# Expert slots of a mixture layer: tiles turned two slots ahead, down products two slots behind

## What was changed

TensorE turns tile i+2 in slot i, into one of two PSUM banks (6 and 7), and the copy goes to one of three buffers instead of two. The down products of slot u run in iteration u+2 instead of u+1, from one of three input buffers. VectorE scales the result and copies the next down weights in the order that follows from it. The first two tiles are turned ahead of the loop, the third as its first step.

```diff
@@ -212,8 +212,8 @@
     xr0 = mv0 + NK * NSLOT // 2
     xring = arena[:, xr0:xr0 + XR * (D + TOPK)].rearrange("p (b c) -> p b c", b=XR)
     places = rtab[:, 0, :].bitcast(F16).rearrange("p (k c) -> p k c", k=NK)
-    xt = hT[:, 0:2 * 128].rearrange("p (b t) -> p b t", b=2)
-    obuf = hT[:, 256:256 + OR * D].rearrange("p (b d) -> p b d", b=OR)
+    xt = hT[:, 0:3 * 128].rearrange("p (b t) -> p b t", b=3)
+    obuf = hT[:, 384:384 + OR * D].rearrange("p (b d) -> p b d", b=OR)
     number = sb("number", [128, TOPK, TT])
     column = sb("column", [128, 128])
     choice = sb("choice", [128, NSLOT, TOPK])
@@ -263,6 +263,7 @@
     pflat = probs[:, :, :, :].rearrange("p a h t -> p (a h t)")
     sgb = [pflat[0:MR, i * CH:(i + 1) * CH] for i in (0, 1)]
     atb = [pflat[0:MR, i * CH:(i + 1) * CH] for i in (2, 3)]
+    atb.append(hT[0:MR, 384 + OR * D:384 + OR * D + CH])
     wdown = rec[:, :, :].rearrange("p a (k d) -> p a k d", k=MC)
     wcur = pflat[:, 4 * CH:4 * CH + 4 * M].rearrange("p (b m) -> p b m", b=2)
 
@@ -1214,17 +1215,18 @@
             def _(pe):
                 def turn(u):
                     pe.wait_ge(tile_loaded[u % XR], 16 * (u // XR + 1))
-                    if u:
-                        pe.wait_ge(tile_copied, u)
-                    pe.transpose(ps[:, 7, 0:128], xring[:, u % XR, 0:D], identf[:, :]).then_inc(tile_turned, 1)
+                    if u >= 2:
+                        pe.wait_ge(tile_copied, u - 1)
+                    pe.transpose(ps[:, 6 + u % 2, 0:128], xring[:, u % XR, 0:D], identf[:, :]).then_inc(tile_turned, 1)
 
                 if layer != 1:
                     pe.wait_ge(weights_loaded, 48)
                     pe.wait_ge(weights_scaled, 2)
                     turn(0)
-                    for i in range(NSLOT + 1):
-                        if 1 <= i and i + 1 < NSLOT:
-                            turn(i + 1)
+                    turn(1)
+                    for i in range(NSLOT + 2):
+                        if i + 2 < NSLOT:
+                            turn(i + 2)
                         if i < NSLOT:
                             pe.wait_ge(expert_copied, i + 1)
                             pe.wait_ge(tile_copied, i + 1)
@@ -1234,18 +1236,16 @@
                                 for k in range(MC):
                                     ins = pe.matmul(ps[0:MR, 2 * (i % 2) + b, k * 128:(k + 1) * 128],
                                                     wcur[:, i % 2, b * M + k * MR:b * M + (k + 1) * MR],
-                                                    xt[:, i % 2, :], start=True, stop=True)
+                                                    xt[:, i % 3, :], start=True, stop=True)
                                 ins.then_inc(gate_up_ready, 1)
-                        if i == 0:
-                            turn(1)
-                        if i >= 1:
-                            u = i - 1
+                        if i >= 2:
+                            u = i - 2
                             pe.wait_ge(down_copied, u + 1)
                             pe.wait_ge(act_ready, u + 1)
                             if u >= 2:
                                 pe.wait_ge(out_copied, u - 1)
                             for k in range(MC):
-                                ins = pe.matmul(ps[:, 4 + u % 2, 0:D], atb[u % 2][:, k * 128:(k + 1) * 128],
+                                ins = pe.matmul(ps[:, 4 + u % 2, 0:D], atb[u % 3][:, k * 128:(k + 1) * 128],
                                                 wdown[0:MR, u % 2, k, :],
                                                 start=k == 0, stop=k == MC - 1)
                             ins.then_inc(down_ready, 1)
@@ -1254,9 +1254,9 @@
             def _(act):
                 def copy_turned(u):
                     act.wait_ge(tile_turned, u + 1)
-                    if u >= 2:
-                        act.wait_ge(gate_up_ready, 2 * (u - 1))
-                    act.activation(xt[:, u % 2, :], ps[:, 7, 0:128], ACT.Copy).then_inc(tile_copied, 1)
+                    if u >= 3:
+                        act.wait_ge(gate_up_ready, 2 * (u - 2))
+                    act.activation(xt[:, u % 3, :], ps[:, 6 + u % 2, 0:128], ACT.Copy).then_inc(tile_copied, 1)
 
                 if layer != 1:
                     def copy_expert(u):
@@ -1272,16 +1272,16 @@
                     copy_expert(1)
                     act.activation(table[:, :], ones[:, 0:1], ACT.Silu)
                     copy_turned(0)
+                    copy_turned(1)
                     for i in range(NSLOT):
+                        if i + 2 < NSLOT:
+                            copy_turned(i + 2)
                         if 1 <= i and i + 1 < NSLOT:
-                            copy_turned(i + 1)
                             copy_expert(i + 1)
                         act.wait_ge(gate_up_ready, 2 * i + 1)
                         if i >= 2:
                             act.wait_ge(act_ready, i - 1)
                         act.activation(sgb[i % 2], ps[0:MR, 2 * (i % 2), :], ACT.Silu).then_inc(silu_ready, 1)
-                        if i == 0:
-                            copy_turned(1)
 
                     for k in range(OR):
                         act.wait_ge(results_stored[k], 16 * len(range(k, NSLOT, OR)))
@@ -1324,27 +1324,28 @@
                     dve.wait_ge(weights_loaded, 48)
                     dve.wait_ge(targets_found, 1)
                     copy_down(0)
+                    copy_down(1)
                     weight(0)
-                    for i in range(NSLOT + 1):
+                    for i in range(NSLOT + 2):
                         if i < NSLOT:
                             dve.wait_ge(silu_ready, i + 1)
                             dve.wait_ge(gate_up_ready, 2 * i + 2)
-                            if i >= 2:
-                                dve.wait_ge(down_ready, i - 1)
-                            dve.tensor_tensor(atb[i % 2], sgb[i % 2], ps[0:MR, 2 * (i % 2) + 1, :],
+                            if i >= 3:
+                                dve.wait_ge(down_ready, i - 2)
+                            dve.tensor_tensor(atb[i % 3], sgb[i % 2], ps[0:MR, 2 * (i % 2) + 1, :],
                                               ALU.mult).then_inc(act_ready, 1)
                             if i + 1 < NSLOT:
                                 weight(i + 1)
-                        if i >= 1:
-                            u = i - 1
+                        if i >= 2:
+                            u = i - 2
                             dve.wait_ge(weight_found, u + 1)
                             dve.wait_ge(down_ready, u + 1)
                             if u >= OR:
                                 dve.wait_ge(results_stored[u % OR], 16 * (u // OR))
                             dve.tensor_scalar(obuf[:, u % OR, :], ps[:, 4 + u % 2, 0:D], slot_w[:, u % XR:u % XR + 1], None,
                                               ALU.mult).then_inc(out_copied, 1)
-                        if i + 1 < NSLOT:
-                            copy_down(i + 1)
+                        if 2 <= i < NSLOT:
+                            copy_down(i)
                     sums, minus_mean, squares = gs[:, 0, :], gs[:, 1, :], gs[:, 2, :]
                     dve.wait_ge(halved, NC)
                     for c in range(NC):
```

## The computation

```python
h = _rmsnorm(x, ln2_w)
topv, topi = jax.lax.top_k(softmax(h @ router_w), 2)      # 8 experts, 2 for each token
weights = sum(one_hot(topi, 8) * (topv / sum(topv))[..., None], axis=-2)
gate = einsum('bsd,edm->bsem', h, w_gate)                 # M = 448
up = einsum('bsd,edm->bsem', h, w_up)
act = silu(gate) * up * weights[..., None]
return x + einsum('bsem,emd->bsd', act, w_down)
```

## Baseline

| what | value |
|---|---|
| time, median of 3 runs | 1803.78 us (1803.44 to 1807.61) |
| profiled execution: its own time, span | 1800.36 us, 1798.6 us |
| TensorE (PE) busy, share of the span | 1641.6 us, 91% |
| VectorE (DVE), ScalarE (ACT), GpSimd (POOL) busy | 76%, 64%, 23% |
| slot loops of the two mixture layers | about 532 to 643 us and 1668 to 1779 us |
| window 1675 to 1770 us: PE busy, ACT busy, POOL busy | 95.00, 62.17, 65.74 us of 95 |
| gate-up products L1235, mean of one, count | 276 ns, x1248 |
| down products L1248, mean of one, count | 275 ns, x624 |

### One profiled run, no edit

The page is one execution under the profiler, slowest core; times in us unless marked ns, Lnnn a source line. Parts: engine busy times, 40 slices in busy tenths (PEclk is TensorE's granted clock), DMA queues, the critical chain, the costliest instruction groups (busy, mean ns, idle before and its releaser), DMA issues. The chain is left out here.

```text
span 1798.6 us, 31907 instructions
## 1 busy us (share of the span) xinstructions
PE 1641.6 (91%) x11424; PEld 763.4 (42%) x11424; DVE 1372.6 (76%) x2912; ACT 1144.1 (64%) x2427; POOL 412.8 (23%) x484
## 2 busy tenths in 40 slices
PE   6899999999949958999999999889999999995895
PEld 3333333334239944333333333343333333332895
DVE  6899978999255558999798995389997989944554
ACT  6365776677846644655766667546557676785664
POOL 6112111001017725103101010141031110100673
PEclk9999999999969979999999999899999999997998
DMA  5300022200011135100202000151002020000113
GB/s 167 94 23 2 1 55 77 80 23 2 2 42 45 46 104 160 42 1 2 54 2 54 3 1 2 58 161 42 2 2 54 2 54 3 2 1 32 42 46 91
DMA packets 56573, 75.48 MB, mean 42 GB/s; under 512 B 10175, under 2 KB 47364, under 8 KB 55296
## 3 DMA queue, kind: packets, MB, share of 16 engines
q1 hardware_dynamic: 50035, 61.86, 12.6%
q0 software_dynamic: 4992, 9.40, 2.1%
q10 hardware_dynamic: 1389, 2.17, 0.3%
HBM read 52.86 MB, written 21.46 MB: 41 GB/s over the span
## 5 line engine op out<-in xcount | busy, mean ns | idle before, releaser
L838 ACT ACTIVATE probs<-ps 128x512 f32<-128x512 f32 (+3 forms) x1920 | 879.2, 543 | 415.9 <-PE ps L983 413.9
L678 DVE TENSOR_REDUCE mpart<-ps 128x1 f32<-128x512 f32 (+3 forms) x1680 | 1013.5, 666 | 108.4 <-PE ps L927 52.2
L927 PE MATMUL ps<-ka,qa 96*128 96x512 bf16 (+3 forms) x1920 | 641.7, 351 | 12.5 <-DMA ka<-ksplit 6.1
L983 PE MATMUL ps<-qa,ka 96*128 96x512 bf16 (+3 forms) x1920 | 601.0, 349 | 5.5 <-DMA qa<-guard 4.8
L996 PE MATMUL ps<-probs,vv 128*9 128x512 f32 (+3 forms) x3840 | 441.2, 531 | 13.7 <-POOL probs L785 7.5
L785 POOL TENSOR_SCALAR_AFFINE_SELECT probs<-probs 128x512 f32<-128x512 f32 x192 | 122.2, 637 | 1155.5 <-ACT probs L838 1155.3
L927 PEld LDWEIGHTS ps<-ka,qa 96*128 96x128 bf16 x1920 | 186.4, 97 | 442.1 <-DVE mpart L678 321.4
L983 PEld LDWEIGHTS ps<-qa,ka 96*128 96x128 bf16 x1920 | 180.9, 98 | 183.8 <-ACT probs L838 68.6
L1235 PE MATMUL ps<-hT,probs 128*112 128x128 f32 x1248 | 152.2, 276 | 0.9 <-ACT hT L1259 0.9
L930 PE MATMUL ps<-mask_rows,identb 128*128 128x128 bf16 x768 | 151.0, 222 | 0.0
L1235 PEld LDWEIGHTS ps<-hT,probs 128*112 128x112 f32 x1248 | 144.7, 180 | 1.4 <-issue 1.4
(11 more groups left out here) (187 smaller groups left out, 953.6 us busy)
## 6 DMA issues: line engine op xcount, KB each, us to landing
qa<-qsplit SPq DMA_DIRECT2D x72, 96.0 KB
ka<-ksplit SPq DMA_DIRECT2D x72, 96.0 KB
qa<-qsplit SPq DMA_DIRECT2D x18, 384.0 KB
ka<-ksplit SPq DMA_DIRECT2D x18, 384.0 KB
probs<-rope SPq DMA_DIRECT2D x12, 512.0 KB, 6.8
qsplit<-arena SPq DMA_DIRECT2D x6, 384.0 KB, 3.3
ksplit<-arena SPq DMA_DIRECT2D x6, 384.0 KB, 2.9
tokens<-arena SPq DMA_DIRECT2D x2, 1040.0 KB, 4.3
```

Source lines behind the costliest of these rows:

```text
L678: dve.tensor_reduce(mpart[:, j % MD, h0:h0 + some, qt, kc], ps[:, bank, 0:some * w].rearrange("p (h w) -> p h w", h=some), axis=AX.X, op=A ...
L838: act.activation(probs[:, s % 2, h, 0:n], ps[:, u % SB, 0:n], ACT.Exp, scale=SCALE).then_inc(probs_ready, 1)
L927: ins = pe.matmul(dst, qa[0:KROWS, b, h0 + k, tile * 128:(tile + 1) * 128], ka[0:KROWS, b, h0 + k, kc * CH:kc * CH + n], start=True, stop= ...
L983: pe.matmul(dst, ka[0:KROWS, b, h, kt * 128:(kt + 1) * 128], qa[0:KROWS, b, h, c * CH + q0:(c + 1) * CH], start=True, stop=True).then_inc( ...
```

## On the chip

Change in run time: +1.2%.

| | before | changed |
|---|---|---|
| median, 8 runs each | 1803.13 us | 1825.2 us |
| ratio, 95% interval | 1 | 1.0118 [1.0103, 1.0133] |
| span of the profiled execution | 1798.6 us | 1827.6 us |
| PE busy | 1641.6 us | 1649.4 us |
| slot loop of the first layer, first turning to last scatter | 532.0 to 644.1 us | 532.6 to 656.6 us |

The change costs 22.1 us (1825.2 - 1803.13). The two loops grew from 112.1 and 112.3 us to 124.0 and 125.6 us, together by 25.2 us in this pair of profiles. The other 4 us between the spans lie outside the code that the diff touches: from the last scatter of the first loop to the first turning of the last one it is 1024.0 us before and 1027.3 us here, and in the five kernels of the experiments, whose code is the same there, 1025.9 to 1032.4 us. The profiled execution of the changed kernel was itself the slowest of its runs, 4 us above the median.

What follows compares the result with a forecast made beforehand. The prediction took TensorE alone to set the pace in the slot loop. It summed 1803.8 us, +4 us for start and end of both layers and +3 us for late landings to 1811 us, range 1805.5 to 1820.

Steps and rivals of the forecast that it cites:

- No gain in the steady state: Slot loop: TensorE alone sets the pace, 2.75 us a slot without gaps; all matmuls stay, so nothing is won.
- The ring of waits: Slot loop: from a down product's end to the turning seven slots on takes 5.5 us, with exactly two slots between.
- Its price: Slot loop: every late landing of a gather stalls TensorE, 0.05 us a slot over 64 slots, +3 us.
- The start: Start of each mixture layer's loop: first gate-up product 2.2 us later, about 0.7 us back, +1.5 us a layer.
- The end: End of each layer's loop: three down products in a row, scatters 1.29 us apart, last scatter about 0.5 us later.

## Afterwards

### Why the prediction's direction was right and its size was not

The main cause of the 22 us: turning tiles two slots ahead and running the down products two slots behind each take one slot from the lead that gathers have over TensorE, and with two of the four slots gone, late landings stall TensorE. The turning waited 20 times inside the two loops of the changed kernel, 18.3 us in all. With gathers issued one slot earlier, and nothing else altered, the changed kernel took 1806.63 us beside 1801.67 us of the kernel before (ratio 1.0025 [1.0014, 1.0036]) instead of 1.0118 [1.0103, 1.0133]. With gathers issued two slots later, the kernel before rose to 1822.74 us (1.0114 [1.0063, 1.0164]) with none of the change in it.

The lead can be measured in the traces, as the time from the start of a tile's gather to the weight load of its turning. It was 7.9 us (median) in the kernel before, 5.1 to 5.2 us with one slot given back, and 2.5 us at its shortest in the changed kernel.

**No gain in the steady state: right.** The prediction read from a chain of TensorE work without gaps that the loosened waits cost nothing. TensorE was busy for 80.00 of 80 us in the loop before. When every new loss was taken out again (gathers one slot earlier, the first product early), with two banks, three buffers and the deferred down products kept, the ratio was 0.9999 [0.9984, 1.0015]: the relaxed order brings nothing that could be measured here.

**The ring of waits: right as a mechanism.** The prediction counted 0.3 us to the scaling, 1.12 us to the scatter, 1.3 us to the gather, 2.7 us for landing and 0.1 us to the turning, 5.5 us against two slots of 2.75 us. One turn of the ring in the changed kernel's first loop shows just these steps: scaling at 632.89, scatter at 634.05, gather at 635.36, turning at 639.07 us, with TensorE idle for 0.97 us ahead of it. The prediction had "three to four" slots in the kernel before; by the order of the code they are four. It left one thing out: in the chain that ended last, two more scatters and gathers stand between the awaited scaling and the late gather, since GpSimd's queue takes as long for each slot as TensorE.

**Its price: the step that failed.** The prediction put the stalls at "0.05 us a slot over 64 slots, +3 us". They came to 18.3 us, 0.29 us a slot, in the profiled execution; over the medians of the runs, the gathers issued one slot earlier took some 17 us away (from 1.0118 to 1.0025). The prediction named the late landings, but the 0.05 us was worked out from no row: it did not count how many of them there are. In the loops of the changed kernel, landing looks like this (min, median, max; line of the gather, first loop, then last loop):

```profile
DMA to landing us min/median/max: 2.5/2.6/4.0
```

```profile
DMA to landing us min/median/max: 2.5/2.7/4.4
```

Of the 64 gathers that stand behind a scatter, the trace has the landing of 56, and 21 of these took 3.0 us or more. Of 5.5 us the other steps leave some 2.7 us, so a landing of 3.0 us comes late unless a stall just before has pushed the turning back: 6 of the 21 cost nothing for that reason. The kernel before had the same tail and hid it behind the slots that the change used up (its first loop):

```profile
DMA to landing us min/median/max: 2.5/2.9/4.1
```

The price could have been worked out beforehand: in the trace of the kernel before, the 64 landings exceed 2.7 us by 21.7 us in all, 0.34 us a slot. That estimate is on the high side, since late landings close together share a stall, and it lies near the 18.3 us that were measured.

Nor is a stall won back. TensorE needs 2.75 us for a slot and has no idle time. GpSimd needs 2.6 to 2.9 us for a scatter and a gather when it waits for no scaling. After a stall the next tiles, already under way, have up to 4.5 us between gather and turning; then GpSimd stands idle for the delayed scaling (2.34 us before the scatter at 634.05) and the lead is again as short as before, so that the next late landing stalls TensorE anew.

On the single transfer, the Trainium skill ("DMA: Bandwidth & Descriptors", section "Anatomy of one DMA — SWDGE (gpsimd) path") gives a fit of about 2.0 us plus the bytes over 436 GB/s, which makes an estimate of 2.15 us for a tile of 66,560 bytes. The changed kernel's trace has 2.5 us at the least, 2.6 to 2.7 at the median and 4.4 at the most from the start of the gather; the measurement decides.

**The start: right, a little small.** The prediction had the first product 2.2 us later and 0.7 us won back. Counted from the first turning, the first product came 2.3 us later in the first layer and 3.0 us later in the last. The winning back was partly eaten in the first layer: the granted clock stood at 0.50 until 541.3 us, against 535.9 us before, so that the second slot's products took 2.8 instead of 1.96 us. With the gathers one slot earlier, moving the first product back to the front shortened the two loops by 4.1 us together, where 3 us had been forecast; the ratio went from 1.0025 to 0.9999, each against its own runs of the kernel before.

That the clock is low behind a long idle stretch of TensorE and rises once it has been busy, at a moment that varies from run to run, is also what the Trainium skill says ("TensorE: Matmul & The Clock Gate", section "What's actually happening"). The traces agree: from 520 to 536 us, where TensorE was busy for 3.15 of 16 us, the granted clock was 0.50, and from 542 us on it was 1.00. With TensorE's order the same, the second slot's products of the first layer took 2.81 us in the changed kernel and 2.35 us in the one with gathers one slot earlier.

**The end: right, as far as profiles show it.** The prediction charged 1 us for two layers. The three scatters in a row are there, and one wait of 0.6 us a layer for the last down weights besides, which the prediction did not have. With the down products deferred alone the two loops took 0.7 us more than before in their profiles (112.3 and 112.8 us against 112.1 and 112.3 us). The medians, 1802.41 us beside 1801.67 us, 1.0001 [0.9983, 1.0019], are too coarse for a cost of that size.

The forecast of slower with 0.60 and of 1811 us was thus too mild: the 4 us for start and end were about 5, and the 3 us for the ring should have been about 17.

### What to carry to other kernels

Before an order is relaxed on one engine, count the slots between the last event that lets a transfer start and the first use of what it brings, along every queue on the way: turning ahead and finishing late both shorten that lead, although neither touches the transfer. Compare the lead with all the landings in the trace, not with the median: sum up what exceeds the lead, since TensorE had no idle time in which to win a stall back. When look-ahead grows by a slot, the prefetch must grow with it; here one slot more, out of a ring that had room for it, undid four fifths of the loss.

### What the runs showed of the hardware

Gathers of 66,560 bytes through GpSimd's queue have a long tail in loops that move only 43 to 47 GB/s in the stretches shown: median 2.6 to 2.9 us, but 3.9 to 4.6 us at the most in a loop, over all seven kernels. The DMA engines were busy for 0.17 to 0.19 of the time. The tail is in part tied to the tile and not to chance: of the 64 tiles gathered behind a scatter, nine took 3.0 us or more in every one of the seven traces and 25 in none, and the last three of each layer took 3.5 to 3.8 us every time. The kernel reads row 0 of the tokens for every empty position of a slot; whether that makes those tiles slow was not tested.

In the loops GpSimd starts a gather 0.30 us after the scatter before it has ended, and mostly waits 0.3 to 0.6 us before the next scatter, with about 1 us of work for each. One scatter and one gather thus fill 2.6 to 2.9 us at a mean busy share of only two thirds (54.03 of 80 us in the kernel before).
